# Projecting each chunk in its own round, folding weights ahead of a convolution, and moving a residual between chunks

## The edit

In the tokens stage the row filters are loaded from ScalarE's queue and the column filters right behind the first image. Chunk k is projected and its tokens copied in round k, not k + 1, and its square is taken in round k + 1, not k + 2. The last tile of the norm is powered and scaled in two halves. The weight transposes and the fold move from the head of the route stage to the end of the tokens stage, between the last projection and the convolution; their buffers are three image buffers and their PSUM the token banks. In the experts stage the residual of the group before is added after the second of the four chunks, not after the fourth.

```diff
@@ tokens, sync
+                    if k == 0:
+                        sp.dma_start(cols[:, :], A["c_cols"]).then_inc(filters, 16)
...
-                sp.dma_start(rows[:, :], A["c_rows"]).then_inc(filters, 16)
-                load(0)
-                sp.dma_start(cols[:, :], A["c_cols"]).then_inc(filters, 16)
-                for k in range(1, 4):
+                for k in range(4):
                     load(k)
@@ tokens, gpsimd      tile_parts(t): one part, two halves for the last tile
+                    for at in tile_parts(t):
+                        nc.gpsimd.tensor_tensor(rstd[t % 3][:, at], variance[t % 2][:, at], P["norm_consts"][0][:, at],
+                                                ALU.pow).then_inc(rstd_ready, 1)
@@ tokens, tensor
                     filter_columns(k)
                     if k + 1 < NC:
                         turn_rows(k + 1)
-                    if k >= 1:
-                        project(k - 1)
                     if k + 2 < NC:
                         filter_rows(k + 2)
-                project(NC - 1)
+                    project(k)
+                pe.wait_ge(loaded, 16 * WEIGHT_LOADS)
+                pe.wait_ge(turned_copied, NC)
+                pe.wait_ge(kept, G8 * NC)
+                for n, w in enumerate((P["wq_raw"], P["wk_raw"], P["wv_raw"])):
+                    turn_weights(n, w)
+                fold_weights()
+                pe.wait_ge(fold_read, 2)
                 pe.wait_ge(toeplitz_loaded, 64)
-                pe.wait_ge(normed, NC)
+                pe.wait_ge(normed, NC + 1)
@@ tokens, scalar
+                act.dma_start(rows[:, :], A["c_rows"]).then_inc(filters, 16)
...
                     spread_maps(k)
-                    if k >= 2:
-                        square_tile(k - 2)
+                    if k >= 1:
+                        square_tile(k - 1)
                     if k + 1 < NC:
                         copy_turned(k + 1)
-                    if k >= 1:
-                        copy_tokens(k - 1)
                     if k + 2 < NC:
                         copy_rows(k + 2)
-                copy_tokens(NC - 1)
-                square_tile(NC - 2)
+                    copy_tokens(k)
+                copy_weights(0)
                 square_tile(NC - 1)
+                copy_weights(1)
+                copy_weights(2)
+                act.wait_ge(folded, 1)
+                nc.scalar.activation(P["score"][:, :], fold[:, :], ACT.Copy).then_inc(fold_read, 1)
+                nc.scalar.activation(P["value"][:, :], values[:, 0:CH * D], ACT.Copy).then_inc(fold_read, 1)
@@ route, tensor      (and the copies of the folded weights on scalar)
-                pe.wait_ge(loaded, 16 * WEIGHT_LOADS)
-                turn_weights(0, P["wq_raw"])
-                turn_weights(1, P["wk_raw"])
-                turn_weights(2, P["wv_raw"])
-                fold_weights()
                 for t in range(NRG + 1):
                     if t < NRG:
                         turn(t)
-                    if t == 7:
-                        pe.wait_ge(fold_read, 2)
@@ experts, tensor
-                    if within(edge, 0):
-                        for c in range(CH):
+                    for c in range(CH):
+                        if c == CH // 2 and within(edge, 1):
+                            residual(g - 1, edge)
+                        if within(edge, 0):
                             up(g, c, edge)
                             spread(g, r, c, edge)
-                    if within(edge, 1):
-                        residual(g - 1, edge)
```

More of the change, by code:

```diff
@@ L211, in tokens @@
         added = sem("conv_added")
+        wt = sem("weights_turned")
+        wc = sem("weights_copied")
+        folded = sem("weights_folded")
+        fold_read = sem("weights_fold_read")
+        weights_turned = [t[0:D, 0:HEADS * 128] for t in x[0:3]]
+        fold, values = ps[0], ps[1]
         loaded = P["weights_loaded"]
@@ L215, in tokens @@
         some = lambda v, t: v[:, t * CB:(t + 1) * CB, :]
+        tile_parts = lambda t: [slice(0, CB)] if t < NC - 1 else [slice(0, CB // 2), slice(CB // 2, CB)]
         ub = u[:, :].rearrange("p (d b) -> p b d", b=B)
@@ L281, in _ @@
                         pool.wait_ge(normed, t - 2)
-                    nc.gpsimd.tensor_tensor(rstd[t % 3][:, :], variance[t % 2][:, :], P["norm_consts"][0][:, 0:CB],
-                                            ALU.pow).then_inc(rstd_ready, 1)
+                    for at in tile_parts(t):
+                        nc.gpsimd.tensor_tensor(rstd[t % 3][:, at], variance[t % 2][:, at], P["norm_consts"][0][:, at],
+                                                ALU.pow).then_inc(rstd_ready, 1)
             @block.tensor
@@ L326, in project, with turn_weights, fold_weights @@
                     last.then_inc(projected, 1)
+                def turn_weights(n, w):
+                    for h in range(HEADS):
+                        last = nc.tensor.transpose(ps[2 * n + h // 4][0:D, (h % 4) * 128:(h % 4 + 1) * 128],
+                                                   w[:, h:h + (D - 1) * HEADS + 1:HEADS], P["ident"][:, :])
+                    last.then_inc(wt, 1)
+                def fold_weights():
+                    pe.wait_ge(wc, 6)
+                    tq, tk, tv = weights_turned
+                    for h in range(HEADS):
+                        nc.tensor.matmul(fold[:, h * D:(h + 1) * D], tq[:, h * 128:(h + 1) * 128],
+                                         tk[:, h * 128:h * 128 + D], start=True, stop=True)
+                    for h in range(HEADS):
+                        s, k = h % 2, h // 2
+                        last = nc.tensor.matmul(values[s * D:(s + 1) * D, k * D:(k + 1) * D],
+                                                tv[:, h * 128:h * 128 + D], P["wo_raw"][:, h * D:(h + 1) * D],
+                                                start=True, stop=True)
+                    last.then_inc(folded, 1)
                 pe.wait_ge(filters, 32)
@@ L389, in square_tile, with copy_weights @@
                     nc.scalar.activation(square[t % 2][:, :], deviation[t % 3][:, :], ACT.Square).then_inc(squared, 1)
+                def copy_weights(n):
+                    act.wait_ge(wt, n + 1)
+                    for i in range(2):
+                        nc.scalar.activation(weights_turned[n][:, i * 512:(i + 1) * 512], ps[2 * n + i][0:D, :],
+                                             ACT.Copy).then_inc(wc, 1)
+                act.dma_start(rows[:, :], A["c_rows"]).then_inc(filters, 16)
                 act.dma_start(P["ident"][:, :], A["c_ident"]).then_inc(ident_loaded, 16)
@@ L434, in scale_tile @@
                 def scale_tile(t):
[L435 to L438, removed]
+                    for n, at in enumerate(tile_parts(t)):
+                        dve.wait_ge(rstd_ready, t + 1 + n)
+                        nc.vector.scalar_tensor_tensor(out=some(ub, t)[:, at], in0=halves(deviation[t % 3][:, :], CB)[:, at],
+                                                       scalar=float(D) ** 0.5, in1=over(rstd[t % 3][:, at], D),
+                                                       op0=ALU.mult, op1=ALU.mult).then_inc(normed, 1)
                 for t in range(NC):
@@ L509, in route @@
         loaded = P["weights_loaded"]
[L510 to L514, removed]
         up_split = sem("up_split")
-        ps_weights = (ps_gates, ps_logit[2:4], ps_gates)
-        fold, values = ps_logit[2], ps_logit[3]
         STEPS = 14
@@ L636, in _ @@
                         norm_square(nc, act, L, t, t % 2)
[L637 to L645, removed]
                     if t >= 2:
```

## The program it belongs to

```python
h = _L0_tok_ref(x, L0_tok_W, L0_tok_b)              # 128 x 64 x 64
h = jnp.concatenate([h, txt], axis=1)               # 128 x 96 x 64
h = h + _L0_attn_ref(_layernorm(h, axis=-1), L0_attn_c)
h = h + _L0_ffn_ref(_layernorm(h, axis=-1), L0_ffn_router_w, L0_ffn_w1, L0_ffn_b1, L0_ffn_w2, L0_ffn_b2)
h = h + _L1_attn_ref(_layernorm(h, axis=-1), L1_attn_Wq, L1_attn_Wk, L1_attn_Wv, L1_attn_Wo)
h = h + _L1_ffn_ref(_layernorm(h, axis=-1), L1_ffn_W1, ...)
# the experts layer
logits = tokens @ router_w.T
rw, re = jax.lax.top_k(softmax(logits), 2)          # and divided by their sum
for e in range(8):
    out = out + combine[:, e:e + 1] * (gelu(tokens @ w1[e] + b1[e]) @ w2[e] + b2[e])
```

## Where the time went without the edit

| what | before |
|---|---|
| median of 3 runs | 911.19 us (911.06 to 913.32) |
| the profiled execution: time, span | 910.7 us, 908.8 us |
| TensorE matmul busy | 796.9 us (88%) |
| VectorE busy | 598.2 us (66%) |
| ScalarE busy | 456.4 us (50%) |
| GpSimd busy | 231.1 us (25%) |
| granted TensorE clock, 0 to 91 us | 1.00 |
| granted TensorE clock, 104 to 222 us | 0.56 |
| granted TensorE clock, 240 to 430 us | 0.94 |

### Profiler output for the unedited kernel

One profiled execution on the slowest core, in us unless ns is written; L12 is line 12 of the kernel. 1 busy time (PEld: TensorE's weight loads), 2 busy tenths in 40 slices (PEclk: granted clock), 3 DMA queues, 4 the chain that ended last, 5 costly groups with the idle time before them and its releaser, 6 DMA issues. The chain is left out here.

```text
span 908.8 us, 20033 instructions
## 1 busy us (share of the span) xinstructions
PE 796.9 (88%) x5712; PEld 586.8 (65%) x5712; DVE 598.2 (66%) x1468; ACT 456.4 (50%) x1060; POOL 231.1 (25%) x327
## 2 busy tenths in 40 slices
PE   6956666649999999399999999999997999999997
PEld 3746565637777778244545454445445999999996
DVE  0796588744788787335555555555554888888886
ACT  4860222214656656146565656555554556555553
POOL 3452355401222222341111111111111223232232
PEclk9999755559999999679999999999997999999999
DMA  9900043330111121322222121222210011111111
GB/s 180 196 7 1 18 87 69 77 65 7 42 44 45 43 49 42 88 68 62 71 55 74 52 78 52 70 60 69 61 39 18 19 36 26 35 34 27 35 26 36
DMA packets 109808, 49.09 MB, mean 54 GB/s; under 512 B 93607, under 2 KB 108923, under 8 KB 109772
## 3 DMA queue, kind: packets, MB, share of 16 engines
q1 hardware_dynamic: 108886, 48.46, 23.5%
q10 hardware_dynamic: 598, 0.17, 0.1%
q0 software_dynamic: 288, 0.02, 0.0%
HBM read 28.94 MB, written 13.37 MB: 47 GB/s over the span
## 5 line engine op out<-in xcount | busy, mean ns | idle before, releaser
L104 POOL TENSOR_TENSOR ln_variance<-ln_power,norm_consts 96x4 f32<-96x4 f32 (+1 forms) x80 | 25.1, 313 | 419.0 <-DVE ln_power L98 418.9
L1255 ACT ACTIVATE attn<-at_scores 96x768 f32<-96x768 f32 x128 | 96.5, 802 | 38.8 <-PE at_scores L1179 38.8
L1293 DVE COPY xm<-at_xm 128x384 f32<-128x384 f32 x64 | 35.7, 557 | 106.6 <-PE at_xm L1165 106.6
L1179 PE MATMUL at_scores<-xm,x_scored 64*96 64x384 f32 x512 | 100.3, 511 | 3.6 <-issue 2.8
L107 POOL TENSOR_TENSOR ln_rstd<-ln_variance,norm_consts 96x4 f32<-96x4 f32 (+1 forms) x80 | 96.5, 1206 | 6.3
L1186 PE MATMUL at_ax<-attn,x_tokens 96*64 96x384 f32 x512 | 95.3, 493 | 0.0
L1297 DVE COPY attn_x<-at_ax 128x384 f32<-128x384 f32 x128 | 70.7, 555 | 34.6 <-PE at_ax L1186 31.2
L1022 DVE TENSOR_TENSOR gated<-hidden,ex_gate 128x384 f32<-128x384 f32 x128 | 69.2, 550 | 36.7 <-ACT hidden L990 22.7
L1494 PE MATMUL la_y<-down_low,hidden_high 128*128 128x256 f32 (+1 forms) x384 | 82.6, 296 | 0.0
L93 ACT ACTIVATE ln_square<-ln_centred 96x256 f32<-96x256 f32 (+1 forms) x80 | 36.3, 454 | 84.8 <-DVE ln_centred L87 84.8
L1494 PE MATMUL la_y<-down_high,hidden_high 128*128 128x256 f32 (+1 forms) x384 | 77.9, 284 | 0.4 <-DVE chosen_output L1635 0.4
(11 more groups left out here) (163 smaller groups left out, 1725.0 us busy)
## 6 DMA issues: line engine op xcount, KB each, us to landing
x_projected<-xt_dram SPq DMA_DIRECT2D x64, 96.0 KB, 2.4
x_scored<-xt_dram SPq DMA_DIRECT2D x64, 96.0 KB, 2.4
image<-in_x SPq DMA_DIRECT2D x8, 441.0 KB
xs<-ln_high SPq DMA_DIRECT2D x32, 96.0 KB, 2.3
xs<-ln_low SPq DMA_DIRECT2D x32, 96.0 KB, 2.3
xn_dram<-ln_out SPq DMA_DIRECT2D x32, 96.0 KB, 1.7
xt_dram<-ln_turned SPq DMA_DIRECT2D x64, 48.0 KB, 2.0
x_tokens<-xn_dram SPq DMA_DIRECT2D x32, 96.0 KB, 2.1
```

Of the source, the lines that this page charges most:

```text
L1179: last = nc.tensor.matmul(ps_s[b % 2][0:T, bank(s)], x[q][side(s), b * T:(b + 1) * T], mv, start=True, stop=True)
L1255: nc.scalar.activation(attn[b][:, :].rearrange("p (s n) -> p s n", s=2), ps_s[b % 2][0:T, :].rearrange("p (s n) -> p s n", s=2)[:, :, 0:CH ...
```

## Measured

Change in run time: -1.6%.

The changed kernel takes 896.99 us (median of 4, 895.92 to 898.29) against 911.48 us before (median of 4, 911.06 to 913.32). The ratio is 0.9838 with a 95% interval of 0.9819 to 0.9857: 1.6% faster, 14.5 us. The profiled execution has a span of 895.1 us against 908.8 us.

A forecast was written before the change was run, and what follows sets the result against it. TensorE was taken to run back to back in tokens, VectorE to pace most of routing, and TensorE to wait for ScalarE in experts. Tokens 3.5, routing 7.5, experts 4.5: 15.5 us off 911.2 gives 895.7 us, range 889 to 902.

The forecast's parts named there:

- the route term: Routing stage: first turn no longer 7.0 us behind the fold, one later round no longer stretched by ScalarE copies; 7.5 us saved.
- the experts term: Experts stage: two residual matmuls fit TensorE's wait ahead of the third chunk, round 4.94 to about 4.80 us; 4.5 us saved.
- the tokens term: Tokens stage: no projection tail, earlier filter loads, split last tile and a perhaps warmer convolution; 3.5 us saved.
- the convolution [...] may start warmer: 1 to 2 us: End of tokens stage: with the weight folding ahead of it, the convolution's slow first three banks may run faster; 1 to 2 us.
- The last chunk's sum: Tokens stage: without a tail projection and with earlier filter loads, it begins at about 62 to 63 us instead of 64.2.
- the round: Tokens stage: projection follows the spread of the same chunk, so a round takes about 6.2 us; column filters started every 6.08.
- The split of the last tile: End of the token norm: splitting hides about half of the last 1.88 us scale behind the power; 0.9 us saved.
- The forecast's way to end slower: Exposed handovers grow each of eight token rounds by over 2 us, lower clock reaches the experts; 916 us, slower chance 0.03.

## Review

### Why the prediction was right, and which of its terms were off

The forecast was 895.7 us in a range of 889 to 902; measured were 896.99 us. It rested on three stage terms: the route term held, the experts term was a little small, and the tokens term was too large. That the sum is off by only 1.3 us is in part luck: between the two profiled executions the experts gave 0.65 us more than forecast and attention an unforecast 0.4, against 1.3 less in the tokens stage and 1.5 lost in two places that the forecast left out.

**The main cause of the gain is TensorE's order of work at the head of the route stage.** The forecast said that the weight fold there held the first turn 7.0 us behind its finished input, and that two ScalarE copies of folded weights stretched one later round by 0.75 us, 7.5 us in all. In the traces the stage became 7.4 us shorter, and both parts are there: VectorE's first use of a turned group came 6.7 us earlier in the stage, and the stretched round went from 4.29 us back to 3.54. With the fold alone put back, the last gates of the stage came 7.51 us later and the kernel took 903.4 us instead of 897.0. In its new place the fold is free: the convolution began at 74.60 us with it and at 74.61 without it, because it waits there for VectorE. "Trainium Architecture — The Big Picture" of the Trainium skill (section "Inside one NeuronCore") says that each engine has its own instruction stream and meets the others only through semaphores; the trace agrees, the turn being ready to run at 100.7 us before the change and standing behind the fold in the stream until 107.79.

**The second cause is a filled wait in the experts.** The forecast took 4.5 us for two residual matmuls of 0.17 us that fit into a wait of 0.2 us, a round of 4.80 us. The round became 4.77 us, from 4.94, and the stage 5.15 us shorter; the residual move alone on the kernel before gave 906.7 against 911.5 us. The same two matmuls put one chunk later, where there is no wait, gave 912.35 against 911.51 us (ratio 1.0005, 0.9996 to 1.0015), with the wait still open. So it is the wait that paid, not an earlier residual as such. The forecast counted about 0.145 us a round; the move saved the residual's whole 0.17 us.

**The step that failed is in the tokens term: "the convolution [...] may start warmer: 1 to 2 us".** By this part of the forecast the convolution was to run faster with the fold standing ahead of it. The tokens term was 3.5 us and measured 2.2. The convolution did not start warmer: it began at a granted clock of 0.50 and took 17.00 us, against 16.56 in the kernel before and 17.34 and 17.40 in two runs that have the old tokens stage unchanged. So this part of the term was worth nothing that can be told from scatter. Moving the fold in front did not bring the upper level to the convolution's start, and neither did more work: with 17 matmuls added whose result nothing reads, TensorE waited for only 0.35 us from 54 us until the convolution, the clock fell all the same, and the convolution took 16.88 us. Its length goes with how long the clock stays at the lower level behind its start (to about 80.4 us in the changed kernel); what sets that moment is not shown.

The other parts came nearly as forecast. The last chunk's sum was forecast at 62 to 63 us and began at 62.06; the round was forecast at 6.2 us and was 6.21. The split of the last tile was to save 0.9 us and saved 0.5, since two half powers cost GpSimd 4.70 us against 4.34 for one. At the start of the convolution the kernel was 2.6 us ahead. With the projection put back one round later it was only 1.4 ahead there, so 1.2 us are each chunk's projection in its own round, the headline part of the change; the medians show 0.6 us for it (897.6 against 897.0), within their scatter. The rest is the split, 0.5 us, and what is left of the earlier filter loads, 0.9 us: the first row filter began 1.44 us earlier, released in both kernels by the column filters' load, but the next one then waited 0.50 us for its image. These two shares are read from the traces; no run moved the loads or the split alone.

**Left out of the forecast** was the last layer, which lost 1.0 us: TensorE's clock was granted at 0.60 on average in its first 10 us, against 0.74 before. A smaller loss of 0.5 us lies ahead of the experts, where 16 warm-up matmuls took 5.75 us instead of 5.26. Both lie within what untouched code differs by from execution to execution: over seven profiled kernels the last layer took 214.2 to 216.2 us and the warm-up 5.26 to 5.75 us. That they come from where the clock's changes happen to fall is read from the granted clock and the durations; no run moved those changes by themselves.

The forecast's way to end slower, each token round growing by over 2 us, did not come: the round grew by 0.13 us, from 6.08 to 6.21.

### What to carry to other kernels

- An engine's stream is a queue. One-time work at the head of a stage delays everything that follows it, even where the engine is rarely the limit; put it where the same engine waits for another one (here 13.9 us stood open in front of the convolution when the fold was put back at the head of the route stage), and check that it ends before that wait does.
- A move inside a loop pays only as much of what is moved as fits into a wait at the new place: the whole 0.17 us a round where 0.2 us stood open, nothing where no wait was. Two positions one chunk apart differed by 5.6 us here; look for the place where neighbouring starts lie further apart than the others.
- One pair of traces does not settle a gain of less than a microsecond where TensorE's clock changes. The same convolution took 16.56, 17.34 and 17.40 us in three profiled executions. Before such a difference is put down to the change, look at the same stage in runs that leave it alone, and at the medians.

### What the runs showed of the hardware

- The clock fell while TensorE was working. In the run with added matmuls it was granted at 1.00 from 68 to 72 us, at 0.65 on average from 72 to 75 us and at 0.50 from 75 to 78 us, with TensorE busy 3.65 of 4 us, 3.00 of 3 and 3.00 of 3. "TensorE: Matmul & The Clock Gate" of the Trainium skill ("What's actually happening") has 1.2 GHz as the idle level and 2.4 GHz as that of a busy engine; the two levels agree with the 0.93 and 0.46 us of one matmul, the fall of the clock in a busy stretch does not, and the measurement decides.
- The granted clock of 1.00 that the profile shows for the tokens stage is not what TensorE ran at there. The changed kernel's eight transposes of 128 columns took 1.92 us at 60.6 us and 1.04 us at 63.7 us; the added matmuls took 0.92 us each at 56 us and 0.46 at 67 us. A column filter took 1.95 or 1.96 us in every round from 10.8 to 54.4 us, so the level did not change in between, and the tokens stage ran at the lower one. The start of the convolution is another case: with the fold put back the profile shows 1.00 there, in the changed kernel 0.50, and the convolution took 17.03 and 17.00 us. The same page of the Trainium skill ("Seeing it yourself") warns that clock events on trn2 have been seen to be unreliable; the durations agree with that warning.
- GpSimd slows down beside some of VectorE's instructions: adding the constant to the variance took 0.22 us in the earlier tiles and 1.68 us in the last one, where VectorE was scaling two tiles, each time with two inputs in SBUF. "GPSIMD Engine Reference" of the Trainium skill ("Specifications") says that the two share their SBUF interfaces, with contention where VectorE's instruction has two SBUF inputs; the trace agrees.
